# The own-node term of a graph layer: products with the identity, or transposes and a sum on VectorE

**Profile.** The page is one execution under the profiler, slowest core; times in us unless marked ns, Lnnn a source line. Parts: engine busy times, 40 slices in busy tenths (PEclk is TensorE's granted clock), DMA queues, the critical chain, the costliest instruction groups (busy, mean ns, idle before and its releaser), DMA issues.

```text
span 1240.2 us, 19203 instructions
## 1 busy us (share of the span) xinstructions
PE 1179.3 (95%) x5452; PEld 712.7 (57%) x5452; DVE 875.8 (71%) x1686; ACT 774.9 (62%) x1668; POOL 459.9 (37%) x397
## 2 busy tenths in 40 slices
PE   5999999999999899999999999999998899999995
PEld 4777777777777333333333346666665556565653
DVE  5665656656656899888899845667766677777774
ACT  5866676667666655766656344556655667676763
POOL 4644445434445456555656731222222200000000
PEclk9999999999999999999999999999999899999998
DMA  9999999999999667667676658888888577777771
GB/s 323 316 355 340 347 335 351 345 353 347 339 352 339 225 201 241 223 210 237 210 229 216 224 203 305 294 306 304 305 293 290 177 248 261 261 254 265 258 268 51
DMA packets 115557, 341.06 MB, mean 275 GB/s; under 512 B 7728, under 2 KB 17200, under 8 KB 99120
## 3 DMA queue, kind: packets, MB, share of 16 engines
q1 hardware_dynamic: 108672, 337.67, 79.1%
q10 hardware_dynamic: 6832, 2.76, 0.8%
HBM read 271.19 MB, written 69.21 MB: 274 GB/s over the span
## 4 chain that ended last, share of the span: by engine, by line
PE 39%; issue 22%; ACT 1%; POOL 1%; DVE 1%; POOLq 1%; DMA 0%; DVEq 0%; ACTq 0%
PE acc_ps L482 17%; PE t_ps L435 8%; PE t_ps L490 5%; PE t_ps L459 2%; PE t_ps L460 2%; PE t_ps L464 2%; PE e L322 1%; PE t_ps L441 1%; PE e L383 1%; POOLq L1161 0%; ACT split_hi_t L706 0%; PE e L390 0%; DMA ring<-kept 0%; POOL sc L1194 0%; ACT junk L623 0%
## 5 line engine op out<-in xcount | busy, mean ns | idle before, releaser
L1041 DVE TENSOR_TENSOR split_lo_t<-ring,split_hi_t 128x1024 fp32r<-128x1024 f32 (+1 forms) x128 | 229.6, 1796 | 122.5 <-PE t_ps L464 95.0
L1092 DVE TENSOR_TENSOR t_lo<-t_ps,t_hi 128x512 fp32r<-128x512 f32 x256 | 171.9, 687 | 144.3 <-ACT t_hi L778 144.0
L706 ACT ACTIVATE split_hi_t<-ring 128x1024 fp32r<-128x1024 f32 (+1 forms) x128 | 190.1, 1486 | 126.7 <-DMA ring<-kept 126.4
L482 PE MATMUL acc_ps<-att_p,nat_a 128*128 128x512 f32 x512 | 239.2, 605 | 2.7 <-POOL att_p L1250 1.6
L1217 POOL TENSOR_TENSOR t_out<-t_hi,t_lo 128x512 f32<-128x512 f32 x128 | 166.8, 1305 | 198.3 <-DVE t_lo L1092 190.7
L1250 POOL TENSOR_TENSOR att_p<-att_w,ring 128x512 f32<-128x512 f32 x128 | 163.1, 1290 | 120.7 <-PE acc_ps L482 54.5
L482 PEld LDWEIGHTS acc_ps<-att_p,nat_a 128*128 128x128 f32 x512 | 91.2, 189 | 143.4 <-issue 111.1
L778 ACT ACTIVATE t_hi<-t_ps 128x512 fp32r<-128x512 f32 x256 | 149.1, 601 | 36.2 <-PE t_ps L519 33.7
L1083 DVE SCALAR_TENSOR_TENSOR att_w<-t_ps,exp_ms,ring 128x512 f32<-128x512 f32 x252 | 171.7, 739 | 0.0
L519 PE MATMUL t_ps<-ident,ring 128*128 128x128 f32 x1024 | 156.9, 278 | 7.8 <-DMA ring<-in_adj_dram 7.8
L519 PEld LDWEIGHTS t_ps<-ident,ring 128*128 128x128 f32 x1024 | 130.8, 144 | 43.7 <-issue 8.8
(11 more groups left out here) (175 smaller groups left out, 1704.7 us busy)
## 6 DMA issues: line engine op xcount, KB each, us to landing
ring<-in_adj_dram SPq DMA_DIRECT2D x128, 1024.0 KB, 6.2
ring<-kept SPq DMA_DIRECT2D x128, 1024.0 KB, 4.8
kept<-t_out SPq DMA_DIRECT2D x128, 512.0 KB, 8.0
x_all<-in_x_dram SPq DMA_DIRECT2D x8, 256.0 KB, 8.8
out_dram<-x_new ACTq DMA_DIRECT2D x8, 256.0 KB, 5.3
w_nat<-in_L_gnn_W_ih_dram ACTq DMA_DIRECT2D x1, 192.0 KB, 4.5
w_nat<-in_L_gnn_W_hh_dram ACTq DMA_DIRECT2D x1, 192.0 KB, 6.3
w_nat<-in_L_gnn_W_msg_dram ACTq DMA_DIRECT2D x1, 64.0 KB, 2.7
```

Of the source, the lines that this page charges most:

```text
L482: nc.tensor.matmul(acc_ps[:, :], nat_a[:, jb, :], att_p[:, jb % PBUFS, :], start=jb == 0, stop=jb == BLOCKS - 1).then_inc(att_mm, 1)
L706: nc.scalar.activation(split_hi_t[:, k % 4, 0:SPLIT[p], :], ring[:, k % SLOTS, B - SPLIT[p]:B, :], ACT.Copy).then_inc(split_hi, 1)
L1041: nc.vector.tensor_tensor(split_lo_slot(p, k), ring[:, k % SLOTS, B - SPLIT[p]:B, :], split_hi_t[:, k % 4, 0:SPLIT[p], :].bitcast(F32), AL ...
L1092: nc.vector.tensor_tensor(t_lo[:, jb % LAG, :], t_ps[jb % LAG][:, :], t_hi[:, jb % LAG, :].bitcast(F32), ALU.subtract).then_inc(lo_ready, 1)
```

**Old kernel.**

- median of three runs: 1241.67 us (1241.48 to 1242.34)
- the profiled execution, time and span: 1241.97 us, 1240.2 us
- mean granted clock of TensorE: 0.992
- TensorE busy: 1179.3 us (95% of the span)
- VectorE busy: 875.8 us (71%)
- ScalarE busy: 774.9 us (62%)
- GpSimd busy: 459.9 us (37%)
- L435, float32 products of L2, 128x512: 256 instructions, 592 ns each
- L441, products with the identity, 128x128: 64 instructions, 275 ns each
- L710, copy of the first half on ScalarE: 16, 575 ns each
- L712, copy to `tmp` on ScalarE: 8, 614 ns each
- L879, `last_half` on VectorE: 16, 692 ns each

**Reference program.**

```python
def _L2_gnn_ref(x, adj, weight):
    adj_hat = adj + jnp.eye(n, dtype=adj.dtype)
    deg = jnp.sum(adj_hat, axis=1)
    d_inv_sqrt = (deg + 1e-08) ** (-0.5)
    support = d_inv_sqrt[:, None] * adj_hat * d_inv_sqrt[None, :]
    out = jnp.matmul(jnp.matmul(support, x), weight)
    return jax.nn.relu(out)

h = jnp.maximum(_layernorm(x, axis=-1), 0.0)
x = x + _L0_gnn_ref(h, adj, ...)      # GRU layer
...
x = x + _L1_gnn_ref(h, adj, ...)      # attention layer
...
x = x + _L2_gnn_ref(h, adj, L2_gnn_weight)
...
x = x + _L3_gnn_ref(h, adj, L3_gnn_W) # hyperbolic layer
```

**Patch.** The four products with the identity and the copy to `tmp` go. TensorE transposes the group's features into the bank `e2` at the same place, ScalarE copies `e2` to `self_t` with tile 5, and VectorE adds `acc_a` and `self_t` into `half_t` with tile 6. In L3 the copy of the first half stays with ScalarE.

```diff
-        tmp = sb("tmp", [P, B, D])
+        self_t = sb("self_t", [P, C])
...
 # TensorE, stored_body
                     if p == L2 and k == 2:
 
-                        pe.wait_ge(self_ready, g + 1)
-                        for b in range(B):
-                            nc.tensor.matmul(acc[:, b * P:(b + 1) * P], tmp[:, b, :], ident[:, :], start=False, stop=False)
+                        transpose4(e2, lambda b: nat_b[:, g * B + b, :]).then_inc(self_ps, 1)
...
 # ScalarE, stored_body
-                    if k == TILES - 2:
+                    if p == L2 and k == TILES // 2 + 1:
+                        act.wait_ge(self_ps, g + 1)
+                        act.wait_ge(half_free, g)
+                        nc.scalar.activation(self_t[:, :], e2[:, :], ACT.Copy).then_inc(self_ready, 1)
+                    if p == L3 and k == TILES - 2:
                         act.wait_ge(tile_done, ((AGG[p] - 1) * GROUPS + g) * TILES + TILES // 2)
                         act.wait_ge(acc_free, p * GROUPS + g)
                         nc.scalar.activation(half_t[:, :], acc_a[:, :], ACT.Copy).then_inc(half_free, 1)
-                    if p == L2 and k == 0:
-                        nc.scalar.activation(tmp[:, :, :], grp(nat_b, g), ACT.Copy).then_inc(self_ready, 1)
...
 # VectorE, stored_body, behind split_lo
+                    if p == L2 and k == TILES - 2:
+
+                        dve.wait_ge(tile_done, g * TILES + TILES // 2)
+                        dve.wait_ge(self_ready, g + 1)
+                        dve.wait_ge(acc_free, p * GROUPS + g)
+                        nc.vector.tensor_tensor(half_t[:, :], acc_a[:, :], self_t[:, :], ALU.add).then_inc(half_free, 1)
```

More of the change, by code:

```diff
@@ L223, in adjacency_stack @@
         den_ps_ready, rden_ready, z_nat = sem("den_ps_ready"), sem("rden_ready"), sem("z_nat")
-        self_ready = sem("self_ready")
+        self_ps, self_ready = sem("self_ps"), sem("self_ready")
         gcn_ps, gcn_scaled = sem("gcn_ps"), sem("gcn_scaled")
```

**Predicted.** The prediction took TensorE to bound the third layer; its saving of 3.6 us, with nothing added for VectorE or ScalarE, gave 1241.67 - 3.6 = 1238.1 us, range 1236.9 to 1239.5.

**After the run.** About level: a run takes 0.4% less time than it did.

| | before | after |
|---|---|---|
| median | 1242.34 us (1240.63 to 1244.82, 7 runs) | 1238.35 us (1235.91 to 1242.74, 7 runs) |
| ratio, 95% interval | | 0.996 (0.9947 to 0.9973) |
| profiled execution, time and span | 1241.97 us, 1240.2 us | 1239.03 us, 1237.2 us |
| mean granted clock of TensorE | 0.992 | 0.988 |
| TensorE busy | 1179.3 us, 5452 matmuls | 1175.2 us, 5420 matmuls |

The change made the kernel faster: the medians differ by 4.0 us, and the ratio's interval stands for 3.4 to 6.6 us of 1242.34.

What follows compares the result with a forecast made beforehand.

Steps and rivals of the forecast that it cites:

- TensorE bounds the layer: Third layer: TensorE is busy for all of two 25 us stretches, so what leaves its queue comes off the end.
- 0.45 us per group, 3.6 us in eight groups, all of it on the path: Third layer, TensorE: four identity products at 0.89 us become four transposes at 0.44 us per group, all saved.
- The sum on VectorE costs nothing: Third layer, behind tile 6's split_lo: 0.69 us per group, 5.5 us in all, ending over 5 us before acc_a is wanted.
- ScalarE's copies are off the path: Third layer: ScalarE loses one 512-column copy per group (tmp) and reads e2 instead of the first half; nothing added.
- The sum of 3.6 us: Whole kernel: only TensorE's saving in the third layer counts, 1241.67 - 3.6 = 1238.1 us.
- The fourth layer's starting waits move up with the end of the third: Start of the fourth layer: its waits should move up with the third layer's end; no separate size given.
- The strongest way to the other side: Third layer: VectorE's sum delays the next split, TensorE waits once per group; 5.5 us against 3.6, 1243.6 us; slower 0.04.

Runs made afterwards that it cites:

- e2: Not a run: the bank into which TensorE transposes the group's features and from which ScalarE copies them to self_t; no time of its own.

**Why the prediction was right.**

The main cause is TensorE's instructions. A float32 product of 128 columns with the identity is two instructions, a float32 transpose of the same block one; the chain of waits shows 0.89 us for four of the former and 0.44 us for four of the latter. With only the transposes turned back into products, and the copies and the sum left where the change had put them, the kernel took 1243.12 us against 1243.38 of the kernel before: ratio 1.0005 (0.9989 to 1.002), where the changed kernel has 0.996 (0.9947 to 0.9973). The third layer, from the first to the last start of its float32 products, is 221.7 us long before and 218.0 after, and 221.1 with the transposes turned back. So in these profiles 3.1 of the 3.7 us are the instructions'. The other 0.6 us are those of a copy on ScalarE that the change also took away.

- *TensorE bounds the layer, so that its saving comes off the end.* It held in seven of the eight groups: TensorE waits for another engine only in the first. It stayed busy for 25.00 of 25.00 us after the change, and with the transposes left out as well (ScalarE copying the features untransposed in their place) the layer shrank again, by 3.2 us, and the kernel took 1235.71 us, ratio 0.994.
- *0.45 us per group, 3.6 us in eight groups, all of it on the path.* The price held. The forecast took the 0.44 us from transposes "between the same neighbours", but those stood behind fp32r products and ahead of float32 ones, and the own-node products the other way round; in their place the new transposes take 0.44 us too, so nothing came of it. "All of it" failed in the first group. Without the copy to tmp and with the products as they were, TensorE waits nowhere in the layer, and it is 221.1 us long. With transposes TensorE arrives 0.45 us earlier in the first group and waits 0.38 us for ScalarE's split: 221.1 - 3.6 + 0.4 = 217.9, against 218.0 read from the starts. The kernel with neither products nor transposes, which saves 0.89 us a group and waits 0.81 us, fits the same sum: 221.1 - 7.1 + 0.8 = 214.8, as measured.
- *The sum on VectorE costs nothing, as it ends long before TensorE needs the bank.* It held. It began at 771.87 us, took 0.68, and VectorE still idled 2.17 us before the next split. With three more such sums in each group, 16 us of work, the kernel took 1239.47 us and the layer's products again ran over 218.0 us.
- *ScalarE's copies are off the path.* It held in seven groups and missed in the first. There ScalarE is late, since the norm of the layer before is still being made: TensorE waited 0.59 us for a split in the kernel before and not at all with the copy to tmp left out, which makes the layer 0.6 us shorter. The time does not resolve that: 1244.14 us, ratio 1.0004 (0.999 to 1.0019).
- *The sum of 3.6 us.* The two misses are of opposite sign, 0.6 us that the missing copy gave and 0.4 us that the first group's saving lost to the wait, and the forecast had neither. That they nearly cancel is luck, and so is how near 1238.1 lies to 1238.35: the forecast starts from 1241.67 us, the median of three runs, and the seven runs beside the changed kernel have 1242.34. The medians differ by 4.0 us, with 3.4 to 6.6 us as the interval; 3.6 lies near its lower end.
- *The fourth layer's starting waits move up with the end of the third.* In the two profiles they did: from the last product of the third layer to the end it was 293.5 and 293.4 us. In the profiles of the four kernels of the experiments it was not so exact: that stretch was 294.8 to 295.8 us.
- *The strongest way to the other side, a split delayed by the sum, at 1243.6 us.* It did not come about; with four sums in place of one the next split still waited 0.38 us for TensorE.

The Trainium skill, FP8 and Floating Point Precision, TensorE Precision Notes, says that true FP32 is four passes through the array. The chain of the kernel after comes near it: a float32 product of 512 columns adds 0.86 us (1.72 us for two, in four instructions), and an fp32r product of 512 columns 0.23, so 3.7 times.

The Trainium skill, TensorE: Matmul & The Clock Gate, Terms, calls the transpose mode four times faster for FP32. Here it is twice as fast as the float32 product, 0.44 us against 0.89 for four blocks, and the measurement decides.

**What to carry to other kernels.**

Where TensorE is full, count its instructions and read their cost from the chain of waits, not from their durations: each instruction of a product and of a transpose of the same block lasts about 275 ns, but the product, with two of them, adds 0.22 us and the transpose 0.11. An exact move of float32 data (a transpose, a product with the identity) that only adds a term can leave the accumulation, if another engine has an idle stretch next to the place where it reads that bank anyway. Check the start of the layer apart: a saving in its first group can end in the wait for an engine that is still busy with the layer before, and a copy that costs nothing in every other group can cost there.

**What the runs showed of the hardware.**

From the last product of the third layer to the end the profiles of the kernels before and after show 293.5 and 293.4 us, those of the four experiments 294.8 to 295.8. Two things differ there, one behind the other. The first is which of VectorE and GpSimd began first on SBUF at the hand-over to the fourth layer. In the kernel after GpSimd began 0.25 us ahead; its timeline rows and those of VectorE:

```profile
966.12 1.27 POOL L1207 TENSOR_TENSOR hyp_lo<-y_nat,hyp_hi 128x512 fp32r<-128x512 f32 x1 [1.91 <-ACT hyp_hi L645]
...
966.37 3.16 DVE L1041 TENSOR_TENSOR split_lo_t<-ring,split_hi_t 128x2048 fp32r<-128x2048 f32 x1 [3.32 <-PE t_ps L462]
```

In the kernel with three more sums VectorE began 0.15 us ahead:

```profile
965.62 2.29 DVE L1042 TENSOR_TENSOR split_lo_t<-ring,split_hi_t 128x2048 fp32r<-128x2048 f32 x1 [3.28 <-PE t_ps L463]
965.77 3.29 POOL L1210 TENSOR_TENSOR hyp_lo<-y_nat,hyp_hi 128x512 fp32r<-128x512 f32 x1 [2.27 <-ACT hyp_hi L646]
```

Each time the first took its 1.27 or 2.29 us, close to the shortest that these instructions show (1.27 and 2.26), and the second took longer by about what was left of the first: 3.16 is 2.29 + 0.87, and 3.29 is 1.27 + 2.02. The Trainium skill, SBUF — State Buffer, SBUF: two separate sides, calls the port pair that the two engines share an exclusive lock and not a bandwidth split, held by whichever starts first; these rows agree. In all four experiments VectorE was first and GpSimd's step took 2.54 to 3.29 us; in the kernels before and after GpSimd was first.

That step lies on GpSimd's way to the weights of the denominators (q_all), and TensorE's wait for them was 0.3 and 0.2 us in the kernels before and after, and 1.6, 1.6, 1.6 and 2.0 us in the four experiments. The longer wait is not in itself the lost time: from the last product of the third layer to the products behind the wait it was 39.7 and 39.4 us, and 39.6 to 40.4 in the experiments. Most is lost behind it, where the second difference lies. From those products to the end it was 253.8 and 254.0 us, and 255.1 to 255.4 in the experiments. The windows of 8.2 us from those products on, first in the kernel after, then in that with three more sums (columns as in the windows above; the granted clock stands third from the end):

```profile
983.20:991.40 8.20, 5.84 (x36) 3.41 (x36) 4.34 (x3) 5.33 (x9) 2.29 (x2) 1.00 0.49 148
```

```profile
983.90:992.10 8.20, 6.10 (x24) 3.98 (x24) 2.78 (x2) 4.71 (x4) 2.27 (x2) 0.79 0.29 119
```

In the kernel after TensorE idled 0.18 us, worked 1.06 us and idled 2.01 us, and the products behind that start 0.23 us apart at the full granted clock. With three more sums it idled 1.64 us, worked 1.06 us and idled 2.01 us, and then the clock fell to the lower of its two levels, 1.2 GHz, where the products start 0.43 us apart:

```profile
987.61 0.63 PE L458 MATMUL t_ps<-split_hi_t,hyp_hi 128*128 128x512 f32 x1
988.04 0.63 PE L459 MATMUL t_ps<-split_hi_t,hyp_lo 128*128 128x512 f32 x1
```

The other three experiments have 0.79 there too, and the kernel before 1.00. That the order of VectorE and GpSimd causes the longer wait, and the longer wait the lower clock, was read from the profiles and not tested by a run of its own.

The rest of what one profile shows and the median doesn't, such as the layers ahead being 0.8 us longer at a granted clock of 0.93 in the first 100 us, where the kernel before had 0.98, comes on top. A change of 3.6 us in 1240 is told from it by the length of its own layer and by many runs, not by one span.
